# The last eight of sixteen tiles of x turned by transposing transfers instead of by TensorE

**Profiler page.** The page is one execution under the profiler, slowest core; times in us unless marked ns, Lnnn a source line. Parts: engine busy times, 40 slices in busy tenths (PEclk is TensorE's granted clock), DMA queues, the critical chain, the costliest instruction groups (busy, mean ns, idle before and its releaser), DMA issues.

```text
span 2395.7 us, 35711 instructions; the slowest of 8 cores (2386.6 to 2395.7 us)
## 1 busy us (share of the span) xinstructions
PE 2346.1 (98%) x12088; PEld 1098.8 (46%) x12088; DVE 1408.9 (59%) x2356; ACT 558.6 (23%) x806; POOL 207.1 (9%) x360
## 2 busy tenths in 40 slices
PE   5999999999999999999999999999999999999999
PEld 3545545444444444444444444444444444444444
DVE  6512364579889755645555654675665555565566
ACT  4524433211214231032023013003103202301300
POOL 0000001000000001101101101100011011011000
PEclk9999999999999999999999999999999999999999
DMA  9603226575745645545444544788864444444487
GB/s 218 159 11 51 32 36 97 97 142 85 145 99 133 140 88 89 88 89 88 86 87 87 86 87 87 162 165 188 185 131 86 87 87 86 87 88 88 89 186 218
DMA packets 126894, 259.90 MB, mean 108 GB/s; under 512 B 13305, under 2 KB 61945, under 8 KB 124162
## 3 DMA queue, kind: packets, MB, share of 16 engines
q0 software_dynamic: 63776, 170.98, 42.4%
q1 hardware_dynamic: 62946, 86.64, 12.7%
HBM read 395.99 MB, written 32.54 MB: 179 GB/s over the span
## 4 chain that ended last, share of the span: by engine, by line
PE 95%; DMA 3%; DVE 1%; issue 1%; ACT 1%; DVEq 0%; ACTq 0%; POOL 0%; SPq 0%; POOLq 0%
PE pt_a L1408 50%; PE pt_b L1408 14%; PE pt_a L1276 6%; PE pt_a L1054 5%; PE pt_b L1206 5%; PE pt_b L1189 5%; PE pt_a L1305 2%; PE pt_b L1305 2%; PE pt_b L1276 2%; DMA pool<-x 1%; PE pt_a L1175 1%; DMA pool<-wb_p 1%; DMA pool<-w_p 1%; DMA bufB<-t_spill 1%; PE pt_a L1177 1%
## 5 line engine op out<-in xcount | busy, mean ns | idle before, releaser
L1849 DVE TENSOR_TENSOR bufA<-pt_a,bufA 128x512 bf16<-128x512 f32 (+1 forms) x480 | 331.8, 692 | 435.0 <-PE pt_a L1408 431.9
L1408 PE MATMUL pt_a<-bufB,pool 128*128 128x512 bf16 x2248 | 507.2, 379 | 0.9 <-ACT bufA L2054 0.8
L1408 PE MATMUL pt_a<-pool 128*128 128x512 bf16 x1536 | 347.5, 379 | 0.2 <-DVE bufA L1849 0.2
L1408 PEld LDWEIGHTS pt_a<-bufB,pool 128*128 128x128 bf16 x2248 | 219.4, 98 | 263.7 <-issue 1.5
L2054 ACT ACTIVATE bufA<-pt_a 128x512 f32<-128x512 f32 x160 | 95.6, 598 | 817.3 <-PE pt_a L1408 817.2
L1408 PE MATMUL pt_a<-bufB,bufA 128*128 128x512 bf16 x1080 | 245.7, 379 | 0.0
L1408 PEld LDWEIGHTS pt_a<-pool 128*128 128x128 bf16 x1536 | 149.6, 98 | 177.6 <-issue 0.7
L2057 ACT ACTIVATE pool<-bufA,b_c 128x512 bf16<-128x512 f32 x192 | 139.0, 724 | 315.8 <-DVE bufA L1849 315.8
L1849 DVE TENSOR_TENSOR bufA<-pt_b,bufA 128x512 bf16<-128x512 f32 (+1 forms) x160 | 110.6, 691 | 144.9 <-PE pt_b L1408 144.8
L1408 PE MATMUL pt_a<-pool,bufA 128*128 128x512 bf16 x768 | 173.6, 379 | 0.0
L980 POOL DMA_DIRECT2D pool<-w_p x168 | 89.8, 538 | 931.7 <-PE pt_a L1408 926.6
(11 more groups left out here) (210 smaller groups left out, 2524.3 us busy)
## 6 DMA issues: line engine op xcount, KB each, us to landing
pool<-w_p POOLq DMA_DIRECT2D x172, 512.0 KB, 8.2
bufA<-w_p POOLq DMA_DIRECT2D x84, 512.0 KB, 8.2
pool<-x SPq DMA_DIRECT2D x16, 1024.0 KB, 8.5
pool<-out_w_p POOLq DMA_DIRECT2D x32, 512.0 KB, 9.2
pool<-in_w_p POOLq DMA_DIRECT2D x16, 512.0 KB, 7.7
bufA<-x SPq DMA_DIRECT2D x32, 256.0 KB, 5.9
out<-bufA SPq DMA_DIRECT2D x32, 256.0 KB, 5.5
bufB<-x SPq DMA_DIRECT2D x32, 256.0 KB, 11.2
```

The source lines that it names most:

```text
L1408: i = e.matmul(bank(u, x), wblk(u, b)[:, k * 128:(k + 1) * 128], X_(name, k) if up else H_(name, k), start=(k == 0 and j in (0, 1, 3)), st ...
L1849: e.tensor_tensor(out, bank(u, x), other, ALU.add).then_inc(s["v_rd"], 1)
```

**Timings so far.**

| what | value |
|---|---|
| device time, three runs | 2404.45, 2563.75, 2725.88 us |
| the profiled execution's own time | 2397.66 us |
| its span on the slowest core | 2395.7 us |
| spans of the eight cores | 2386.6 to 2395.7 us |
| TensorE matmul busy | 2346.1 us, 98% of the span |
| VectorE, ScalarE, GpSimd busy | 1408.9, 558.6, 207.1 us |
| bytes moved by the DMA engines of the core | 259.90 MB |

**Reference program.**

```python
xn = _layernorm(x)                                  # no weights
def attn(x):                                        # called with xn
    h = _layernorm(x) * ln1_w + ln1_b
    h = h @ in_w + in_b                             # 2048 x 2048
    y = _ssm_heads(h, A, Bm, Cm, Dm)                # 16 heads, recurrence over the tokens
    y = y @ out_w + out_b
    x = x + y
    m = _layernorm(x) * ln2_w + ln2_b
    return x + gelu(m @ w1 + b1) @ w2 + b2          # hidden size 8192
def ffn(x):                                         # called with xn
    logits = x / norm(x) @ router_w                 # 8 experts, the best 2 are kept
    return sum(combine[:, e] * (x @ Wa[e] @ Wb[e]) for e in range(8))
out = x + attn(xn) + ffn(xn)
```

**Modification.** Tiles 8 to 15 are no longer transposed by TensorE and copied out by ScalarE and VectorE. SyncE issues one `dma_start_transpose` per tile, from the normalised tile in `bufB` to its place in `bufA`. It waits for the normalisation of its tile, and, from tile 9 on, for the turn before it. The semaphores `qr0` to `qr3`, which count stores later on, count the turns here, so their later waits are raised by 32. The normalisation of tiles 12 to 15 waits for the turn of the tile that had its buffer before, and router products and units wait for turns. The model that orders the steps is given 3.0 us for a turn, on a resource of its own.

```diff
         add(("norm", t), "a", 2.3, [("nb", t)])
-        add(("tr", t), "p", 1.0, [("norm", t)])
-        add(("trv", t), "v", 1.3, [("tr", t)])
-        add(("tra", t), "a", 1.2, [("tr", t)])
-        add(("rtm", t), "p", 1.0, [("trv", t), ("tra", t)], 2)
+        if t < 8:
+            add(("tr", t), "p", 1.0, [("norm", t)])
+            add(("trv", t), "v", 1.3, [("tr", t)])
+            add(("tra", t), "a", 1.2, [("tr", t)])
+        else:
+            add(("trd", t), "s", 3.0, [("norm", t)])
+        add(("rtm", t), "p", 1.0, [("trv", t), ("tra", t)] if t < 8 else [("trd", t)], 2)
...
             add(("unit", m, g), "p", 3.5,
-                [("prep", m), ("trv", 4 * g + 3), ("tra", 4 * g + 3)], 10 + 20 * g + m)
+                [("prep", m)] + ([("trv", 4 * g + 3), ("tra", 4 * g + 3)] if g < 2 else
+                                 [("trd", 4 * g + 3)]), 10 + 20 * g + m)
...
-    free = {"dma": 2.0, "p": 0.0, "v": 4.0, "a": 0.0}
+    free = {"dma": 2.0, "s": 0.0, "p": 0.0, "v": 4.0, "a": 0.0}
...
         for i in range(4):
-            e.wait_ge(s[f"qr{i}"], 128)
+            e.wait_ge(s[f"qr{i}"], 160)
...
     def sync(e):
...
         for st in HEAD:
-            if st[0] == "xload":
+            if st[0] == "trd":
+                t = st[1]
+                e.wait_ge(s["a_norm"], t + 1)
+                if t > 8:
+                    e.wait_ge(s[f"qr{(t - 1) % 4}"], 16 * ((t - 1) // 4 - 1))
+                e.dma_start_transpose(
+                    out=bass.AP(bufA, t * 128, [[NT * D, 128], [D, NT], [1, 128]]),
+                    in_=xntile(t)).then_inc(s[f"qr{t % 4}"], 16)
+            elif st[0] == "xload":
...
+        def x_turned(t0, t1):
+
+            for t in range(t0, t1):
+                if t >= 8:
+                    e.wait_ge(s[f"qr{t % 4}"], 16 * (t // 4 - 1))
+                elif t == t1 - 1:
+                    e.wait_ge(s["a_tr"], t1)
+                    e.wait_ge(s["v_tr"], t1)
...
             elif st[0] == "rtm":
                 t = st[1]
-                e.wait_ge(s["a_tr"], t + 1)
-                e.wait_ge(s["v_tr"], t + 1)
+                x_turned(t, t + 1)
...
             elif st[0] == "unit":
                 m, g = st[1:]
                 e.wait_ge(s["v_pr"], m + 1)
-                e.wait_ge(s["a_tr"], 4 * (g + 1))
-                e.wait_ge(s["v_tr"], 4 * (g + 1))
+                x_turned(4 * g, 4 * g + 4)
...
                 if n >= 4:
-                    e.wait_ge(s[f"qr{g}"], 16 * (n // 4))
+                    e.wait_ge(s[f"qr{g}"], 32 + 16 * (n // 4))
...
             elif st[0] == "norm":
                 t = st[1]
                 e.wait_ge(s["v_nb"], t + 1)
-                if t >= 4:
+                if t >= 12:
+                    e.wait_ge(s[f"qr{t % 4}"], 16)
+                elif t >= 4:
                     e.wait_ge(s["p_tr"], 2 * (t - 3))
```

**Forecast.** TensorE and the DMA engines were both taken as close to their limits in the first 110 us. From 2401 us, minus 7.3 of transposes, plus 13 of waits and 2 for a turn's path, gave 2409 us, range 2391 to 2446.

**Effect.** Change in run time: +0.89%.

The changed kernel took 1.0089 of the time before, 95% interval [1.0065, 1.0114]: 0.0089 x 2401 us is 21 us more, where 8 us were forecast (2409 us) in a range up to 2446 us.

What follows compares the result with a forecast made beforehand.

Steps and rivals of the forecast that it cites:

- TensorE is full in the opening, the DMA engines are too, and the change trades one for the other: In the first 110 us, TensorE is nearly full and the DMA engines are at 0.96 of capacity until about 90 us.
- From 110 us on TensorE runs full with the DMA engines almost idle: After the first 110 us, TensorE alone is at its limit and the DMA engines have almost nothing to do.
- Eight transposes of 0.91 us are taken off TensorE, 7.3 us, all on the path as long as TensorE isn't left waiting: In the opening, removing eight tiles' transposes from TensorE saves 8 x 0.91 = 7.3 us if TensorE never waits.
- A turn takes 1.7 us at the rate of the x traffic, a lower bound, and two to four times that is possible: On the DMA engines, 512 KB at 305 GB/s takes 1.7 us, eight 14 us at least; two to four times possible.
- Some 13 us show as waits, since TensorE's order is fixed, and 2 us more for the longer path of a turn: On TensorE in the opening, about 13 us of the 14 us delay become waits, plus 2 us for a turn's path.
- At 4 to 5 us a turn the waits grow to 40 us: Slower turns make TensorE's waits some 40 us and the time 2435 us, which carries the range.
- The way in which it would end faster, delayed tiles hidden behind TensorE's backlog: Delayed loads and turns hide behind TensorE's remaining units, only 7.3 us is seen, and the kernel ends at 2394 us.

**Why the prediction had the direction and missed the size.**

A turn is the transposing transfer of one of the last eight tiles of x, and a unit is sixteen products with `in_w`. The main cause: TensorE issues its steps in a fixed order, in which the router product of each late tile stands where a turn of 3.0 us would have let it stand. The turns land later than that, by their own length and by the loads they delay, and TensorE waits 21.4 us for them (mean of the cores), with units that it could do standing behind. With a turn priced at 10.0 us in the model that makes the order, the same turns, one of them 21.75 us long, left 0.9 us of waits, and the kernel took 0.9992 [0.9982, 1.0001] of before instead of 1.0089 [1.0065, 1.0114]. The new price also moved three loads of x ahead of turns and some steps of the other engines, which no run parts from TensorE's order; moving loads alone made it no better (1.0124).

- *TensorE is full in the opening, the DMA engines are too, and the change trades one for the other.* Right. The load traffic and the turns then met from 75 to 95 us.
- *From 110 us on TensorE runs full with the DMA engines almost idle.* Only the stretch from 120 to 130 us shows that. The one before it, in the kernel before (core 7, us, busy time of the five engines, clock, DMA share, GB/s), has the DMA engines at 0.64:

```profile
110.00:120.00 10.00, 10.00 (x75) 5.21 (x73) 3.04 (x12) 2.95 (x8) 2.27 (x4) 1.00 0.64 80
```

  These are the loads of `mats_p`, which start once all tiles are normalised. In the changed kernel they met the last turn, which took 9.5 to 11.8 us on the eight cores; TensorE waited 4.5 us for it in the mean.
- *Eight transposes of 0.91 us are taken off TensorE, 7.3 us, all on the path as long as TensorE isn't left waiting.* The work taken off was there: the transposes' matmuls were busy for 11.7 us instead of 20.1, so 8.4 us less. That all of it shortens the kernel was not borne out. In the nearest thing to a test, the kernel with turns priced at 10.0 us, the last unit started 2.8 us earlier than before, and the time can't be told from that of before. Part went to other waits: the units waited 5.5 to 7.4 us for their prepared weights, where it was 1.8 to 3.2 before; the weights' loads share the DMA engines with the turns, which is the likely reason and wasn't tested.
- *A turn takes 1.7 us at the rate of the x traffic, a lower bound, and two to four times that is possible.* The bound was far from the size. The least from issue to landing was 4.3 us, the median of a core 5.5 to 6.2 us, the longest of a core 9.5 to 18.0 us. The rate of 305 GB/s came from loads in packets of 5 KB (16.86 MB in 3312 packets); a turn moves 512 KB in some 2080 packets under 512 bytes.
- *Some 13 us show as waits, since TensorE's order is fixed, and 2 us more for the longer path of a turn.* **This is the step that failed: the mechanism was right, the term was mis-sized.** The waits for turns were 21.4 us, where the sum had 13 + 2. It had 14 us of added DMA time, at the lower bound of a turn; the last router product came 20.6 us later (135.4 against 114.8 us, means of the cores). Of the 21.4 us, 8.9 were spent on the second turn, which met loads. Another 8.6 were spent on the last two, whose router products follow the one before with no unit or one unit between; the last but one took only 4.3 to 5.5 us, and still cost 4.1.
- *At 4 to 5 us a turn the waits grow to 40 us.* Also off, the other way: with a median near 6 us the waits were 21.4, because most of a turn runs beside units. Waits don't scale with the sum of the turns, but with how far each lands behind its place in the order.
- *Not in the sum:* TensorE's clock. After a long wait TensorE ran at the lower level of 1.2 GHz for a time (granted clock 0.50 from 88 to 95 us, in which it was idle, and up to 98 us, in which it worked); the units' 512 matmuls were busy for 123.2 us against 117.8 before (means of the six cores whose records are whole), so 5.4 us. The waits for loads of `in_w` grew by 0.6 us in the mean. The terms then come near what was seen: 21.4 + 5.4 + 0.6 - 8.4 = 19.0 us, where the last unit started 22.5 us later. Of the other 3.5 us, 1.8 were there when the units began (36.5 against 34.7 us), ahead of the first turn; the rest isn't taken apart.
- *The way in which it would end faster, delayed tiles hidden behind TensorE's backlog.* It didn't happen with the order given, as TensorE can't reach its backlog. It is what happened with the turns priced at 10.0 us, though at 0.9992 [0.9982, 1.0001] nothing clear was won.

What made the tiles late has two parts. The turns as mere traffic, with the waits on SyncE's queue, cost 14 us under a fixed order: added to the kernel before, with no product waiting for them, they made it 1.0059 [1.0041, 1.0077]. The transposing itself adds when a turn is in flight with loads. With plain copies of the same bytes and pieces the longest took 10.3 us instead of 18.0 and the kernel 1.0054 [1.0036, 1.0072]; that interval overlaps the changed kernel's, and a copy also held SyncE for less time at its issue, 0.6 us where a turn held it for some 3.6. How the first part divides between traffic and SyncE's waits stays open. Moving the loads ahead of the turns alone didn't help (1.0124): the first turn, which TensorE's order needs next, then stood behind three more loads and took up to 27 us. The effects overlap and are not to be added up.

The Trainium skill, "Advanced Engine Details and Errata", section "X-Bar Transpose (TRN2)", states that "TRN2 transpose DMAs are as fast as regular DMAs". By itself this holds here against a copy in pieces of 256 bytes: 4.3 us each. Next to loads it doesn't: 18.0 against 10.3 us at the longest in the order of the change, 27 against 16 with the loads moved ahead.

**What to carry to other kernels.**

- Where a static order is made from a model of durations, a step that is moved to another engine must be priced at what it takes there, from issue to landing and among the transfers that it will meet, before the move is judged. Here the change of that one number from 3.0 to 10.0 us was worth more (1%) than all the transposes that were taken off TensorE.
- A transfer put on a queue that is already full costs more than its bytes: it delays what stands behind it and, by its waits, what could have started. Look for a stretch with a high DMA share and few GB/s.
- Taking work off the busiest engine brings only what that engine can use. Read beside it which loads feed it and whether they have room.

**What the runs showed of the hardware.**

- Turning a 128 x 2048 bf16 tile by a transposing transfer took 4.3 us from issue to landing with nothing else in flight, and about 2080 packets under 512 bytes. The same bytes copied in pieces of 256 bytes took 4.1 to 4.4 us at the least.
- In flight with loads of x (1 MB) and `in_w`, such a transfer took 9.3 to 18.0 us on the eight cores, and 16.5 to 26.9 with more loads ahead of it. The others slowed with it: with the loads ahead of the turns, over 10 us, the packets' time came to 1.17 of the DMA engines' capacity and 66 GB/s were moved, against 0.96 and 279 GB/s with loads alone. A packet's record lasted 138 ns in the mean instead of 24. Copies in the same places took 8.2 to 16.3 us.
- Beside four loads of `mats_p` (0.79 MB in all) from GpSimd's queue, such a transfer took 9.5 to 11.8 us.
- On core 2 the load of `in_w` that GpSimd issued during the second turn landed 16.9 us after its issue; in the kernel before, the same core's loads of `in_w` took 7.6 us in the median and 11.6 at the longest. The Trainium skill, "DMA: Bandwidth & Descriptors", section "Rules for kernel authors", says that transfers issued from different engines run on the same 16 DMA engines and interleave. The trace agrees: a slow transfer on one queue slows the other.
- The issue of a turn kept SyncE for 1.7 to 7.9 us in the changed kernel (3.5 to 3.7 in the median of a core), and that of a plain load of x for 0.4 us.
